# The planner's lengths for SyncE's steps, set to the time that issuing their transfers takes

**Profiler page.** How to read it: one execution, slowest core, us unless ns; L and a number is a source line. 1 busy time by engine, 2 the same in 40 slices (tenths; PEclk the granted TensorE clock), 3 DMA queues, 4 the chain that set the end, 5 groups by cost and what they waited for, 6 DMA issues and landing times. The chain is left out here.

```text
span 2291.9 us, 48678 instructions
## 1 busy us (share of the span) xinstructions
PE 1751.4 (76%) x18176; PEld 1080.2 (47%) x18176; DVE 1396.4 (61%) x2755; ACT 1145.3 (50%) x1914; POOL 671.5 (29%) x697
## 2 busy tenths in 40 slices
PE   1789888766589898767658988975677899896774
PEld 0445445343355564435335555533445555553464
DVE  2877676375576665556655766646576576663731
ACT  1446545423367776531436776752155677663233
POOL 0434332022333323412322333341142333333202
PEclk9899999877899999977879999996788999998787
DMA  5300000032511111012341112012242111101354
GB/s 198 91 9 11 9 9 2 16 102 73 116 43 43 54 53 31 22 50 78 107 83 53 44 47 62 17 27 75 58 128 77 44 46 53 44 17 41 91 151 154
DMA packets 135002, 139.29 MB, mean 61 GB/s; under 512 B 27208, under 2 KB 118472, under 8 KB 134216
## 3 DMA queue, kind: packets, MB, share of 16 engines
q1 hardware_dynamic: 130656, 127.58, 20.3%
q0 software_dynamic: 4096, 8.40, 1.2%
HBM read 104.91 MB, written 28.90 MB: 58 GB/s over the span
## 5 line engine op out<-in xcount | busy, mean ns | idle before, releaser
L986 DVE TENSOR_REDUCE mx<-PS 128x2 f32<-128x1024 f32 (+3 forms) x384 | 361.9, 953 | 161.8 <-PE PS L790 88.2
L1134 ACT ACTIVATE P<-PS 128x1024 f32<-128x1024 f32 (+3 forms) x384 | 306.5, 811 | 240.9 <-PE PS L819 119.8
L856 PE MATMUL PS<-w_qkv,hT 128*128 128x512 f32 x384 | 205.4, 633 | 5.8 <-DVE rb L1021 4.0
L1258 POOL TENSOR_TENSOR nrm<-nrm,minus_half 128x16 f32<-128x16 f32 x64 | 195.4, 3053 | 5.3
L833 PE MATMUL PS<-P,Vst 128*9 128x512 f32 (+3 forms) x1536 | 166.4, 506 | 16.0 <-ACT P L1134 15.7
L1247 POOL COPY V_C<-V_A 64x520 f32<-64x520 f32 x56 | 36.0, 642 | 470.4 <-ACT V_A L1163 278.7
L815 PE MATMUL PS<-Qs,Ks 51*128 51x512 bf16 (+3 forms) x768 | 130.3, 341 | 52.9 <-DVE sm L1044 24.2
L790 PE MATMUL PS<-Ks,Qs 48*128 48x512 bf16 (+3 forms) x768 | 132.0, 340 | 39.7 <-DVE sm L1044 12.5
L459 ACT ACTIVATE h_exp<-PS,w_exp 128x128 f32<-128x128 f32 x368 | 104.6, 371 | 114.1 <-PE PS L419 113.5
L419 PE MATMUL PS<-xgT,w_exp 128*128 128x128 f32 x736 | 110.1, 299 | 57.4 <-DMA w_exp<-in_w_exp 56.5
L1041 DVE TENSOR_REDUCE mxl<-PS 128x4 f32<-128x512 f32 x128 | 82.4, 685 | 88.2 <-PE PS L888 87.9
(11 more groups left out here) (225 smaller groups left out, 4041.0 us busy)
## 6 DMA issues: line engine op xcount, KB each, us to landing
w_exp<-in_w_exp SPq DMA_DIRECT2D x92, 514.0 KB, 3.9
parts_dram<-parts SPq DMA_DIRECT2D x96, 128.0 KB, 2.4
xp<-xpos_dram SPq DMA_DIRECT2D x64, 128.0 KB, 2.2
Ks<-parts_dram SPq DMA_DIRECT2D x192, 32.0 KB
xg<-xg_dram SPq DMA_DIRECT2D x92, 64.0 KB, 3.2
y_dram<-y_exp SPq DMA_DIRECT2D x92, 64.0 KB, 3.6
Qs<-parts_dram SPq DMA_DIRECT2D x48, 96.0 KB
Ks<-parts_dram SPq DMA_DIRECT2D x96, 48.0 KB
```

The source lines that it names most:

```text
L856: pe.matmul(bank(use, n), hT[:, 128 * i:128 * i + 128], w_qkv[:, l, INNER * third:INNER * third + INNER], start=True, stop=True).then_inc( ...
L986: dve.reduce_max(mx[:, G % 2, 2 * p:2 * p + 2, i % 4, lo // 512], two_banks(("ma", "mb"), m, hi - lo), AX.X).then_inc(S("max_read"), 1)
L1134: act.activation(P[:, n % NP, :, 0:hi - lo], two_banks(("ka", "kb"), n, hi - lo), ACT.Exp, scale=1.0 / math.sqrt(DH)).then_inc(S("exp"), 1)
L1258: pool.tensor_tensor(flat, flat, minus_half[:, 0:2 * LH], ALU.pow).then_inc(S("nrm"), 1)
```

**Timings so far.**

| | before |
|---|---|
| median of 3 runs | 2306.3 us (2301.21 to 2308.79) |
| the profiled execution | 2293.66 us, its span 2291.9 us |
| busy: PE, DVE, ACT, POOL | 76%, 61%, 50%, 29% of the span |
| DMA | 139.29 MB, 61 GB/s over the span |
| mean granted TensorE clock | 0.893 of full speed |

**Computes.**

```python
def forward(x):                                        # x: 4 x 1024 x 128
    x = x + attention(norm(x), W_qkv, W_o)             # 16 heads of 8, causal softmax
    for l in range(2):                                 # local feed-forward of layer 0
        q, k, v = heads(shift(x) @ wqkv[l])            # 8 heads of 64, windows of 64
        q, k = xpos(l2norm(q) * qs[l], l2norm(k) * ks[l])
        x = x + window_attention(q, k, v) @ wo[l]
        a, g = split(layernorm(shift(x)) @ w1[l] + b1[l])
        x = x + (a * gelu(g)) @ w2[l] + b2[l]
    n = norm(x)
    y = linear_attention(phi(rope(n @ Wq.T)), phi(rope(n @ Wk.T)), n @ Wv.T) @ Wo.T
    gates = top2(softmax(n @ gate_w.T + gate_b))
    return x + y + sum(gates[e] * (gelu(n @ w1[e] + b1[e]) @ w2[e] + b2[e]) for e in range(8))
```

**Change tried.** Only numbers in the planner's calls change: the lengths of SyncE's steps, from 0.1 to 1.2 us before to 0.4 to 6.8 us. No instruction of a step changes; the orders and the banks that the planner derives can.

```diff
-  plan.add("SP", "e_load", s, t - 0.5 * span, 0.1, [s >= nx and ("PE", "e_turn", s - nx)], landing=2.5)
-  plan.add("SP", "e_fetch", s, t - 0.4 * span, 0.4, [s >= nw and ("PE", "e_down", s - nw)], landing=4.5)
+  plan.add("SP", "e_load", s, t - 0.5 * span, 0.4, [s >= nx and ("PE", "e_turn", s - nx)], landing=2.5)
+  plan.add("SP", "e_fetch", s, t - 0.4 * span, 1.2, [s >= nw and ("PE", "e_down", s - nw)], landing=4.5)
...
-  plan.add("SP", "e_keep", s, t + 0.55 * span, 0.1, [("ACT", "e_keep", s)], landing=2.4)
+  plan.add("SP", "e_keep", s, t + 0.55 * span, 0.4, [("ACT", "e_keep", s)], landing=2.4)
...
   # layer 0: "rotate" and "split" 0.1 -> 0.4, "turn_max" 0.1 -> 0.4, "max_in" 0.2 -> 0.8,
   # "tables" 0.1 -> 0.4, "shift" 0.2 -> 1.1, and
-  add("SP", "stack", k, 1.2, [("SP", "split", 4 * j + 1), ("SP", "split", 4 * j + 3)], landing=3.0)
+  add("SP", "stack", k, 6.8, [("SP", "split", 4 * j + 1), ("SP", "split", 4 * j + 3)], landing=3.0)
...
   # layer 1: "phi" and "split" 0.1 -> 0.4, and
-  add("SP", "stack", c, 1.0, [("SP", "split", 4 * j + 1), ("SP", "split", 4 * j + 3), c >= 2 and ("PE", "scores", 8 * (c - 1) - 1)], landing=3.0)
+  add("SP", "stack", c, 6.8, [("SP", "split", 4 * j + 1), ("SP", "split", 4 * j + 3), c >= 2 and ("PE", "scores", 8 * (c - 1) - 1)], landing=3.0)
```

More of the change, by code:

```diff
@@ L643, in layer0 @@
                     add("ACT", "rotate", r, 0.6, [("DVE", "rotate", r), j and ("SP", "split", 2 * r - 3)])
-                    add("SP", "rotate", r, 0.1, [("ACT", "rotate", r)], landing=2.4)
+                    add("SP", "rotate", r, 0.4, [("ACT", "rotate", r)], landing=2.4)
                     for u in (2 * r, 2 * r + 1):
@@ L647, in layer0 @@
                         add("ACT", "split", u, 0.6, [("DVE", "split", u)])
-                        add("SP", "split", u, 0.1, [("ACT", "split", u)], landing=2.4)
+                        add("SP", "split", u, 0.4, [("ACT", "split", u)], landing=2.4)
                 for j in range(2):
@@ L664, in layer0 @@
                     add("POOL", "turn_max", G, 1.9, [("DVE", "turn_max", G), G and ("SP", "turn_max", G - 1)])
-                    add("SP", "turn_max", G, 0.1, [("POOL", "turn_max", G)], landing=2.4)
-                    add("SP", "max_in", G, 0.2, [("SP", "turn_max", G)], landing=2.6, same=("turn_max", G))
+                    add("SP", "turn_max", G, 0.4, [("POOL", "turn_max", G)], landing=2.4)
+                    add("SP", "max_in", G, 0.8, [("SP", "turn_max", G)], landing=2.6, same=("turn_max", G))
                 for n, (G, p, i, lo, hi) in enumerate(units2):
@@ L684, in layer0 @@
                     l, i = divmod(n, NT)
-                    add("SP", "tables", n, 0.1, [n >= NXP and ("DVE", "rotate_k", n - NXP), n >= NXP and ("DVE", "rotate_q", n - NXP)], landing=2.5)
+                    add("SP", "tables", n, 0.4, [n >= NXP and ("DVE", "rotate_k", n - NXP), n >= NXP and ("DVE", "rotate_q", n - NXP)], landing=2.5)
                     for step, use in (("k", "k"), ("q", "q")):
@@ L713, in layer0 @@
                 for f in range(NF):
-                    add("SP", "shift", f, 0.2, [("DVE", "xs", 4 * f + 3), f >= 2 and ("PE", "turn_h", f - 2)], landing=2.5)
+                    add("SP", "shift", f, 1.1, [("DVE", "xs", 4 * f + 3), f >= 2 and ("PE", "turn_h", f - 2)], landing=2.5)
                     add("POOL", "shift", f, 0.6, [("DVE", "xs", 4 * f + 3), f >= 2 and ("PE", "turn_h", f - 2)])
@@ L1454, in layer1 @@
                     add("ACT", "phi", r, 0.6, [("DVE", "phi", r), j and ("SP", "split", 2 * r - 3)])
-                    add("SP", "phi", r, 0.1, [("ACT", "phi", r)], landing=2.4)
+                    add("SP", "phi", r, 0.4, [("ACT", "phi", r)], landing=2.4)
                     for u in (2 * r, 2 * r + 1):
```

**After the run.**

| | before | after |
|---|---|---|
| median | 2307.3 us (4 runs, 2301.21 to 2308.79) | 2236.75 us (4 runs, 2230.23 to 2242.42) |
| profiled execution's span | 2291.9 us | 2228.5 us |
| mean granted TensorE clock | 0.893 | 0.906 |

What follows compares the result with a forecast made beforehand. The prediction took the kernel as bound by the order in which its engines take their steps. From 2306 us it took 42 us for the stall and zero for the rest, expecting 2264 us, between 2225 and 2318.

Steps and rivals of the forecast that it cites:

- The stall and its place: Layer 0, three loop passes: TensorE idles for the fifth expert tile's weights behind three stacks, 56.5 us in all; change acts most there.
- How it goes away: In layer 0's passes the plan, with 6.8 us per stack, fetches weights earlier or places score blocks ahead of that tile.
- Three quarters of the wait is won: Layer 0's three passes: about three quarters of the 56.5 us wait is won, 42 us, since gap-filling work comes from full use.
- Layer 1 and the last stage at zero: Second layer's attention keeps its waits; the last stage changes order but runs once; both put at zero.
- The way to the slower side: SyncE's queue: a fetch behind a table-buffer wait makes a new stall each pass, 2363 us; slower by over 0.3% had chance 0.20.

**Why the prediction was right, and where it was too small.**

The main cause of the measured outcome is one number of the plan, the length of layer 0's stack. The planner believed a stack of 18 transfers held SyncE for 1.2 us; on the chip each of the three stacks ahead of the stall held it for 6.4 to 7.5 us. So the plan had the fifth expert tile's weights landed 39.5 us after the stage's start, while in the first pass the tile could only start at 64.3, and it set that tile on TensorE ahead of work that needs no expert weights. In the three loop passes TensorE stood still for 19, 23 and 14 us, with nearly everything else. With that one length corrected and nothing else the kernel was 41 us faster (ratio 0.9823, 0.9751 to 0.9894) and TensorE's wait for expert weights fell from 56.5 to 9.0 us; with that one length put back and all others new only 17 us of the 66 stayed, and the wait was 49.2 us.

**The stall and its place: right.** The prediction read a wait of 56.5 us off the trace and said that the change would act there. It fell to 12.6 us, and layer 0 in the three passes became 50.0 us shorter, with TensorE's busy time there unchanged (1106.8 and 1106.2 us).

**How it goes away: one of the two ways that were named.** The prediction allowed for an earlier fetch or for score blocks ahead of the tile, without saying which. It was the second. The tile's multiplication starts 64.3 us after the stage's start before and 64.0 after; TensorE is busy 11.52 of the 19.10 us ahead of it, against 0.26 of 19, and 17 score blocks stand ahead of it, against 9. With the new lengths the planner has the weights at 58.1 us, still 6 us too early, and 5.34 us of waiting are left in that pass. When the planner kept all its old lengths and was only told that this one fetch lands 20 us later than it had thought, the wait fell to 14.8 us and the time by 26 us (ratio 0.9885, 0.9842 to 0.9928).

**"Three quarters of the wait is won", 42 us: about right for that part, but the fraction was a guess.** No row of the trace before gave it. Layer 0's stack length gave 41 us by itself (24 to 57) and 49 us on top of the other lengths. Telling the planner of the one late fetch gave 26 us for 42 us of wait taken away, which suggests that work that is moved into a gap is not all gained. That the rest is lost to engines that run at nearly full use afterwards fits the traces but wasn't shown by itself.

**Layer 1 and the last stage at zero: the terms that were mis-sized.** The prediction said that the attention of the second layer keeps its waits, and that the last stage gives nothing. The new lengths in layer 1 alone gave 7 us (ratio 0.9970, 0.9943 to 0.9997), and in every trace with them the four runs of layer 1 add up to 373.6 to 375.1 us, against 381.2 to 382.4 with the old ones. Where the 7 us come from is open: TensorE's wait of 11.9 us for restacked keys goes away, but one of 13.1 us for the experts' gate values stands in its place. The last stage is 2.6 us shorter in the trace, and layer 0 of the first sequence, which the prediction did not name, 3.5 us; both are about what traces of one order differ by there (88.3 to 90.6 us for the last stage, 388.9 to 392.3 for that layer 0). By the two traces, 8 us more than the forecast 42 came from the three passes, and 13 from these other stages.

**What stays open.** 41 us from layer 0's stack length and 7 us from layer 1 make 48 of 66. The other 18 us, with an uncertainty of about that size (the interval of the 41 us alone is 24 to 57), fall to the remaining lengths of layer 0, to the last stage and to how they go with the stack's; with the stack's length alone put back, the three passes were still 10 us shorter in the trace, but two traces of the old order differ by 13 us there. They were not taken apart further.

**The way to the slower side: it didn't come, but it is real.** The prediction feared that a transfer would get behind a wait of SyncE's queue and stall TensorE anew, at 2363 us, a time above the range that it gave. In the change it doesn't happen: 12.6 us of waiting for weights is left. A stall of this kind does come when the new orders of the engines are run with SyncE's old order in layer 0: the wait for weights stays at 13.2 us, but a token load stands ahead of a stack in the queue and waits for a step that TensorE now takes later, and TensorE waits 24.3 us for keys; the kernel was 34 us faster and not 66. The other way round, SyncE's new order beside TensorE's old one, nothing was gained (ratio 0.9974, 0.9939 to 1.0008) and the wait for weights was 73.5 us. So with the new order of the computing engines alone about half of the gain stays (34 of 66 us, the 7 of layer 1 among them), with the new transfer order alone nothing that can be told, and the whole came only with both from one plan that knows how long the queue is held.

**What to carry to other kernels.**

Where a program's order is planned ahead, a step's length in the plan has to include the time that issuing holds its queue: here a row of 18 transfers held it for 6.4 to 7.5 us ahead of the stall, and everything queued behind it comes that much later. Look in the trace for a stretch in which all engines stand still behind one transfer, and ask first whether the waiting engine could have been given other work; here the transfer was never made earlier. The planner's own estimate of the end is no guide to this: it said 407.0 us for the stage before and 408.3 after, while in the traces the first pass went from 444.1 to 430.5.

**What the runs showed of the hardware.**

A fetch of 514 KB takes 3.9 us from issue to landing in the median, but 9.2 us (613.75 - 604.54, until TensorE starts on it) when it is issued behind three stacks, with a DMA share of 0.80 over the 19 us. The plan's landing of 4.5 us was short by as much again. The Trainium skill's page "DMA: Bandwidth & Descriptors", section "Two DMAs through the same engine are not ordered", says that within one queue of one DMA engine descriptors start in order; that agrees with a fetch that comes late behind a long row of others, though no run here tells queueing from shared bandwidth.

A stall also costs clock. After its 19.28 us of idling TensorE's eight expert multiplications took 2.08 us, against 1.06 us for the eight of an earlier tile in the same pass:

```profile
584.63 1.06 PE L419 MATMUL PS<-xgT,w_exp 128*128 128x128 f32 x8
```

In the windows around the stalled eight the granted clock was 0.50, which is the level of 1.2 GHz:

```profile
613.00:614.40 1.40, 0.66 (x3) 0.66 (x4) 0.00 (x0) 0.00 (x0) 0.00 (x0) 0.50 0.54 204
614.40:616.00 1.60, 1.60 (x9) 1.23 (x8) 0.00 (x0) 0.14 (x1) 0.00 (x0) 0.50 0.11 33
570.00:580.00 10.00, 6.38 (x45) 4.34 (x45) 8.74 (x14) 6.41 (x17) 8.24 (x6) 1.00 0.38 103
```

In the last of these windows, ahead of the stall, it is 1.00. The Trainium skill's page "TensorE: Matmul & The Clock Gate", section "What's actually happening", says that the throttled state is the default and activity releases it; the windows agree. The change doesn't avoid that price at the fifth tile in the first two passes: its multiplications take 2.08 us again in both, in the first behind 5.34 us of waiting and at a granted clock of 0.50. In the third pass they take 1.16 us.
